# Second norm and scores of a mixer group one step later, and ACT's std behind the gates

**Profile.** How to read it: one execution, slowest core, us unless ns; L and a number is a source line. 1 busy time by engine, 2 the same in 40 slices (tenths; PEclk the granted TensorE clock), 3 DMA queues, 4 the chain that set the end, 5 groups by cost and what they waited for, 6 DMA issues and landing times.

```text
span 361.0 us, 6362 instructions
## 1 busy us (share of the span) xinstructions
PE 270.4 (75%) x1358; PEld 197.7 (55%) x1359; DVE 251.0 (70%) x928; ACT 223.1 (62%) x551; POOL 243.3 (67%) x280
## 2 busy tenths in 40 slices
PE   4665266665565489999998989999999999997000
PEld 3233133443244378988896978788965555553000
DVE  3888569778978648684444778974455988789635
ACT  6846655977774455555562655555646765798852
POOL 3495774777777777777731777777726777777750
PEclk9985665586655569999998999999999999999555
DMA  4999999911111156666755899877741121224621
GB/s 115 312 295 287 277 262 317 257 54 50 51 53 52 58 152 188 202 210 193 205 170 154 209 258 236 236 183 203 187 115 39 49 58 44 52 54 109 166 52 51
DMA packets 85979, 56.07 MB, mean 155 GB/s; under 512 B 8352, under 2 KB 82368, under 8 KB 85952
## 3 DMA queue, kind: packets, MB, share of 16 engines
q1 hardware_dynamic: 58112, 31.11, 32.1%
q0 software_dynamic: 7168, 14.69, 14.6%
q10 hardware_dynamic: 20672, 9.97, 9.8%
HBM read 25.86 MB, written 29.88 MB: 154 GB/s over the span
## 4 chain that ended last, share of the span: by engine, by line
PE 57%; DVE 19%; ACT 13%; issue 5%; DMA 4%; SPq 1%; ACTq 0%; DVEq 0%
PE bank L1435 12%; PE bank L1460 8%; PE bank L1492 5%; PE bank L1497 5%; PE bank L1500 5%; PE bank L1311 5%; PE bank L1444 4%; PE bank L1430 4%; DMA xb<-xs_dram 3%; DVE st L668 2%; ACT yk L605 2%; PE bank L1328 2%; PE bank L1342 2%; ACT yk L620 1%; DVE left L695 1%
## 5 line engine op out<-in xcount | busy, mean ns | idle before, releaser
L398 POOL DMA_INDIRECT yk<-ys_dram,row_ys x112 | 111.3, 994 | 54.6 <-issue 34.8
L389 POOL DMA_INDIRECT xs_dram<-xn_all,row_xs x112 | 112.0, 1000 | 41.2 <-issue 33.5
L1435 PE MATMUL bank<-w,xbT 128*128 x304 | 65.5, 340 | 1.0 <-ACT xbT L567 1.0
L1020 DVE TENSOR_TENSOR act_a<-silu,bank 128x192 f32<-128x192 f32 x76 | 26.8, 353 | 40.3 <-ACT silu L570 36.9
L1435 PEld LDWEIGHTS bank<-w,xbT 128*128 128x128 f32 x304 | 50.1, 199 | 1.4 <-issue 1.2
L1460 PE MATMUL bank<-w2s,aT 96*128 x304 | 48.7, 282 | 0.1
L567 ACT COPY xbT<-bank 128x256 f32<-128x256 f32 x76 | 28.3, 373 | 32.3 <-PE bank L1430 30.3
L1460 PEld LDWEIGHTS bank<-w2s,aT 96*128 96x128 f32 x304 | 39.9, 191 | 2.6 <-issue 1.8
L570 ACT ACTIVATE silu<-bank 128x192 f32<-128x192 f32 x76 | 25.2, 331 | 24.4 <-PE bank L1435 23.9
L1029 DVE COPY yb<-bank 128x256 f32<-128x256 f32 x76 | 32.1, 422 | 8.1 <-PE bank L1460 6.9
L605 ACT ACTIVATE yk<-yk,wt_all 128x128 f32<-128x128 f32 x111 | 34.6, 389 | 0.0
(11 more groups left out here) (208 smaller groups left out, 482.4 us busy)
## 6 DMA issues: line engine op xcount, KB each, us to landing
xb<-xs_dram SPq DMA_DIRECT2D x152, 64.0 KB
ys_dram<-yb ACTq DMA_DIRECT2D x76, 128.0 KB
xs_dram<-zeros SPq DMA_DIRECT2D x2, 2048.0 KB, 15.1
ys_dram<-zeros SPq DMA_DIRECT2D x1, 2816.0 KB, 13.8
ys_dram<-zeros SPq DMA_DIRECT2D x1, 2304.0 KB, 16.6
x_sb<-in_L_attn_x_dram SPq DMA_DIRECT2D x8, 256.0 KB, 5.8
xs_dram<-xn_all,row_xs POOLq DMA_INDIRECT x112
yk<-ys_dram,row_ys POOLq DMA_INDIRECT x112, 2.6
```

Source lines behind the costliest of these rows:

```text
L389: pool.indirect_dma_start(out=xs[h], out_offset=bass.IndirectOffsetOnAxis(ap=row_xs[:, j, k:k + 1], axis=0), in_=xn2_all[:, j, :], in_offs ...
L398: pool.indirect_dma_start(out=yk[h][:, j - h * TP, k, :], out_offset=None, in_=ys[h], in_offset=bass.IndirectOffsetOnAxis(ap=row_ys[:, j, ...
L1435: ins = pe.matmul(ps_gu[o][:, b * 2 * I:(b + 1) * 2 * I].rearrange("t (w a i) -> t w a i", w=2, a=1), xbT[:, o, b, :], w13[:, :, bass.ds(e ...
```

**Old kernel.**

| | before |
|---|---|
| median of three runs | 361.86 us |
| profiled execution, its own time | 362.79 us |
| span of the profiled execution | 361.0 us |
| busy in the span: PE, DVE, POOL, ACT | 270.4, 251.0, 243.3, 223.1 us |
| mixer steps 2 to 8 in the span | about 34 to 127 us |
| first transpose of an expert block | 127.25 us |
| share of PE in the chain that ended last | 57% |

**Reference program.**

```python
# mixer, on layernorm(x)
it = sigmoid(x @ Wi.T + bi);  rt = sigmoid(x @ Wr.T + br)
at = exp(-8.0 * softplus(cap_lambda) * rt)
gx = sqrt(1.0 - at ** 2) * (it * x)
h  = scan over rows: h = at * h + gx
x  = x + layernorm(h)
# experts, on layernorm(x)
scores = sigmoid(x @ gate_w.T)
topk_ids = top_k(scores + e_bias, 4);  topk_w = the scores there / their sum
out = sum over the 4 experts of topk_w * ((silu(x @ w1) * (x @ w3)) @ w2)
x = x + layernorm(out)
```

**Change tried.** ACT takes the Tanh and Exp pieces of group b first, then the std of the mixed rows of c and the root of b, both with the Sqrt table, and norms c's rows behind the root. The second norm of a group on DVE (`inverse_1`, `norm_1`), its transposes and logits on PE and its copy and score on ACT come in the next step, so that all three engines have a step 9 for group 7. The Tanh table is asked for behind `std_1`. DVE's order changes with it. Nothing is computed otherwise than before.

```diff
--- before.py
+++ after.py
@@ -492,29 +492,32 @@
 
             def step(s):
                 a, b, c, e = s + 1, s, s - 1, s - 2
-                if real(c):
-                    std_h(c)
-                if real(e) and e > 0:
-                    score(e)
-                if real(c):
-                    norm_h(c)
+                if e == 0:
+                    e = None
                 if real(b):
                     gate_r(b)
+                if real(e):
+                    turned_1(e)
                 if real(b):
                     factor(b)
                     gate_i(b)
+                if real(e):
+                    score(e)
+                if real(c):
+                    std_h(c)
+                if real(b):
                     root(b)
                 if s == 0:
                     std_x(2)
                 if real(c):
-                    std_1(c)
+                    norm_h(c)
                 if real(a):
                     turned_x(a)
                 if a + 1 in BY_ACT:
-
                     norm_x(a + 1)
                 if real(c):
-                    turned_1(c)
+                    std_1(c)
+                    act.preload_act_table(ACT.Tanh)
 
             def second():
 
@@ -824,39 +827,39 @@
                 a, b, c, e = s + 1, s, s - 1, s - 2
                 if e == 0:
                     e = None
+                if real(e):
+                    inverse_1(e)
+                    norm_1(e)
                 if real(c):
                     stats_h(c)
                     spread_h(c)
-                    inverse_h(c)
-                    shift_h(c)
                 if e in LATE:
 
                     rows_cast(e - 1)
-                if real(e):
+                if real(b):
+                    square(b)
+                    gate(b)
+                if real(e) and e < G - 1:
                     best(e)
                     take_out(e)
                     chosen(e)
                 if real(c):
-                    add_h(c)
-                    stats_1(c)
-                    spread_1(c)
+                    inverse_h(c)
+                    shift_h(c)
                 if real(b):
-                    square(b)
-                    gate(b)
-                if real(e):
+                    weight_in(b)
+                if real(e) and e < G - 1:
                     rows(e)
                     if e + 1 not in LATE:
                         rows_cast(e)
                     if routed(e) < GT:
                         scores_of(e)
                 if real(b):
-                    weight_in(b)
-                if real(c):
-                    inverse_1(c)
-                if real(b):
                     scan(b)
                 if real(c):
-                    norm_1(c)
+                    add_h(c)
+                    stats_1(c)
+                    spread_1(c)
 
             def second():
 
@@ -1005,7 +1008,7 @@
             stats_x(5)
             spread_x(5)
             second()
-            for s in range(2, G + 1):
+            for s in range(2, G + 2):
                 step(s)
                 if GH + 2 <= s < GH + 5:
                     tables(0, s - GH - 2)
@@ -1345,18 +1348,20 @@
 
             def step(s):
                 a, b, c, e = s + 1, s, s - 1, s - 2
+                if e == 0:
+                    e = None
                 if real(b):
                     gate_i(b)
-                if real(e) and e > 0:
-                    positions(e)
+                if real(e):
+                    turn_1(e)
+                    logits(e)
+                    if e < G - 1:
+                        positions(e)
                 if real(a):
                     turn_x(a)
                     gate_r(a)
                 if real(b):
                     turn_h(b)
-                if real(c):
-                    turn_1(c)
-                    logits(c)
 
             def second():
 
```

**Forecast.** The mixer was taken as bound by a loop of waits through PE, ACT and DVE, not by an engine. Minus 2.9, plus 0.4, plus 1.7 gave minus 0.8 us, so 361.1 us, between 359.3 and 363.4 us.

**Effect.** Run time went down by 1.0%.

Four runs of the changed kernel took 356.27, 357.32, 358.76 and 359.00 us, median 358.04 us, beside 361.62 us for four of the kernel before: ratio 0.9895, 95% interval 0.985 to 0.994. Two later comparisons on other chips, with more runs, gave less: 0.9945 (0.9911 to 0.9979; 11 runs against 17) and 0.9954 (0.9926 to 0.9982; 12 against 21). So the first comparison says 3.6 us, the larger ones say 2.0 and 1.7 us. The ratios and their intervals are of the runs in the fast state, so that they can differ a little from the ratios of the medians.

A forecast was written before the change was run, and what follows sets the result against it.

The forecast's parts named there:

- Step 2: Mixer's step 2: gates and factor fill ACT's wait for statistics, Tanh load moves behind std_1; xnT copy 2.9 us earlier.
- Four steady steps: Mixer's steps between xnT copies at 46.33 and 96.32 us: 12.6 us each instead of 12.5, plus 0.4 us together.
- The half clock: PE's clock in the mixer's loop: a step estimated 12.0 us at full clock, 13.4 us at half; 12.6 us taken.
- The end: Mixer's end: group 7's second norm and scores behind the tables, group 6's scores ahead of them; together plus 1.7 us.
- One for one to the end: From mixer to experts: what the mixer wins, the experts can start earlier by; sum minus 0.8 us.

**Why the prediction was wrong, and where it was right.**

The forecast was 361.1 us, 0.8 us under the kernel before, in a range from 359.3 us; measured were 358.04 us. The main cause of the gain is the one forecast, an earlier first block of the experts: from the start of step 2 to the first copy of a block the kernel before took 94.6 and 95.0 us in two profiles, the changed one 92.9 to 93.2 us in three, 1.75 us less by the means. With a table load of 1.28 us put in front of the experts, the first copy was back at 127.86 us (127.97 us before), and the total was back too: ratio 0.9987 (0.9954 to 1.002) to the kernel before, with 0.9945 and 0.9954 for the changed kernel. The direction and the path were right. The step that failed is the sum over the mixer: the four steady steps were put 2.3 us too long and the end 1.7 us too short. That these two largely cancel is luck.

- **Step 2, forecast minus 2.9 us: right.** It took 9.6 us instead of 12.86 us, minus 3.2 us. The recurrence and input gates of a group fill the wait for the mixed rows' statistics, and the Tanh load leaves the chain.
- **Four steady steps, forecast plus 0.4 us: the wrong term.** They took 48.3 us instead of 50.2 us by the means, minus 1.9 us; a step is 12.1 us long where I took 12.6 us. The sum put second norm, logits, score, choice, scan, add and statistics one behind the other into the loop, 12.0 us at full clock, and a part of a half clock's loss on top. In the trace the loop passes beside the logits and the score: neither stands in the chain of any of the four steps, and in the last two the scan, the add and the statistics don't either. This is the chain of one step of the changed kernel (L1314 the recurrence gate's matmul, L1331 the transposes of the next group, L1307 the input gate's matmul, L1338 the transposes of the second norm):

```profile
80.37 2.07 PE bank L1314 x2
82.44 0.85 PE bank L1331 x4
...
83.41 1.30 PE bank L1307 x2
84.72 0.45 PE bank L1338 x4
...
85.67 0.82 ACT at L453
...
86.52 0.69 DVE at L811
87.21 0.60 DVE gated L805
```

  After the transposes (L1338) ACT copies them and makes the factor (L453) and the gate, DVE squares (L811) and gates (L805), and the logits of 1.08 us run in that time; the score follows ACT's gate without a wait. The half clock (1.2 GHz) was not the error: the recurrence gate's matmul still took 2.07 us in each of the four steps. In a step of the kernel with unit transposes put into PE's pauses it took 1.13 us, and that step 11.3 us. So the loop at full clock is an estimated 11.3 us or less, not 12.0 us, and the clock costs about 0.8 us a step, near the 0.6 us that the sum had for it. The granted clock of the four steps was 0.68 in the mean, 0.64 before. The logits, behind 4.8 us of PE's work in a row (3.8 us before), ran at full clock (1.08 us; 2.4 GHz) in all of these steps, where before some took 1.9 us. The Trainium skill says of this clock, in "TensorE: Matmul & The Clock Gate", section "Part 1: The HAM clock gate (the "warmup" mystery)", that activity releases the throttle. The 1.08 us behind the longer row of matmuls agrees with that.
- **The end, forecast plus 1.7 us: mis-sized the other way.** From the end of step 6 to the first copy it took 35.1 us instead of 31.76 us, plus 3.4 us. I had group 7's norm and scores behind the tables and group 6's ahead of them, but missed that two pieces of the first half's tables (from which the blocks' loads take their rows), 1.1 us on DVE and 1.6 us on PE, were issued at the end of step 7 and so came to stand in front of group 6's second norm and transposes once these moved to step 8. With the two pieces moved behind them the stretch took 32.45 us, 2.7 us less, and the total fell to 0.9895 (0.9867 to 0.9923) of the kernel before, with 0.9954 (0.9926 to 0.9982) for the changed kernel on the same chip. What the forecast did name comes to the 0.7 us that are left over the kernel before, not to 1.7 us.
- **One for one to the end: right for this lead, and not far beyond it.** The table load of 1.28 us in front of the experts cost 1.2 to 1.5 us by the ratios, though the intervals overlap. With unit transposes in the steps the first copy came another 3.4 us earlier, and the total stayed at 0.993 (0.9903 to 0.9956) of the kernel before. With more of them, in the mixer's end and at the hand-over from the first half's blocks to the second's too, the first block came 7.2 us earlier and the total only fell to 0.9924 (0.9888 to 0.9959). In both the second half's blocks then waited for the scatters: in the first of the two the last one's landing took 2.27 us, and the loads behind it 3.94 us; in the second SyncE waited 8.1 us for the scatters, 3.0 us in the changed kernel.
- **The range left out what differs between executions.** In the first comparison the difference of the two profiles was 3.8 us, of which 1.5 us were there at the first block. Of the others 0.8 us were a load of 4.51 us in the kernel before that its second profile does not have, and 1.4 us PE's half clock at the hand-over between the halves, which the kernel before had in both profiles and the changed one in one of three (hand-overs of 7.3 to 7.6 us with it, 5.9 to 6.2 us without). Those I hold for chance, which is argued for the clock and not shown: PE's pause there is 1.0 to 1.2 us long whether the clock falls behind it or not, and the changed kernel was found with and without the fall. The Trainium skill says, in the same section of "TensorE: Matmul & The Clock Gate", that how long matmuls run at the low level differs between runs of one kernel. The profiles agree. Also, the profiled execution of the kernel before was longer than its unprofiled ones (362.79 us beside 361.27 to 362.01 us), so the two profiles show more than the change gives. With 11 and 12 runs of the changed kernel against 17 and 21 the gain is 2.0 and 1.7 us, near the mixer's 1.75 us; on the 361.86 us of the forecast that would be 359.9 and 360.2 us, inside the range.

The two parts of the change gain only together. ACT's and DVE's new order with the second norm left in its step took 365.74 us, the deferral with their old order 367.23 us, beside 359.53 us for the kernel before: in the one the gates wait for the copy and the logits, in the other the score waits behind the gate's matmul and delays the gates.

**What to carry to other kernels.**

When a loop of waits bounds a pipeline of several engines, write the new loop down as each engine's order gives it, and ask for each piece whether another engine does something longer beside it: the logits I had in the sum cost nothing, and the tables that I had not looked at cost 2.7 us. Work that moves to the next stage comes to stand behind everything that was issued at the end of the old one, so read what lies between. Before a saving is followed to the end of the kernel, look which other chain ends close behind: here 2.7 us more of lead, from the moved tables, took an estimated 2.1 us off the total by the ratios, and 7.2 us more, from unit transposes, only an estimated 1 us, with the scatters ahead of it. Whether the 3.4 us from the steps alone pay less than the tables' 2.7 us isn't shown: the two intervals overlap, and the spans of the two profiles are 355.5 and 355.6 us.

**What was not expected of the hardware.**

- The same kernel differs by several us between executions: 355.5 to 360.9 us in 11 runs of the changed kernel, 358.6 to 362.7 us in 17 of the kernel before. The hand-over between the halves, at half clock in some (1.4 us longer), and late loads of blocks are two places where profiles of one kernel differ.
- A switch of ACT's table cost 1.28 us and nothing more that the trace shows: in the changed kernel the load starts 0.02 us behind ACT's gate and the std 0.01 us behind the load (timeline of ACT: start, length, instruction).

```profile
38.78 0.69 ACT L457 ACTIVATE ti<-bank,bias_i 128x512 f32<-128x512 f32 x1 [1.17 <-PE bank L1307]
39.49 1.28 ACT L434 ACT_TABLE_LOAD   x1
40.78 0.30 ACT L434 ACTIVATE stdh<-mvh,eps_c 128x4 f32<-128x4 f32 x1
```

  The Trainium skill, "ScalarE: Activation LUTs", section "What ACT_TABLE_LOAD costs", gives 1283 ns for the load, which agrees, and about 1380 ns more for a drain, which this trace does not show.
